# A chain of four transformer layers on one core: the front's engine orders written anew

**Profiler page.** The page is one execution under the profiler, slowest core; times in us unless marked ns, Lnnn a source line. Parts: engine busy times, 40 slices in busy tenths (PEclk is TensorE's granted clock), DMA queues, the critical chain, the costliest instruction groups (busy, mean ns, idle before and its releaser), DMA issues. The chain is left out here.

```text
span 2148.0 us, 47850 instructions
## 1 busy us (share of the span) xinstructions
PE 2027.3 (94%) x19010; PEld 1699.1 (79%) x19010; DVE 1398.8 (65%) x2966; ACT 930.2 (43%) x2620; POOL 823.8 (38%) x1235
## 2 busy tenths in 40 slices
...
## 3 DMA queue, kind: packets, MB, share of 16 engines
...
## 5 line engine op out<-in xcount | busy, mean ns | idle before, releaser
L2088 PE MATMUL l2a_ps_y<-l_wo,l2a_oT 128*128 128x256 f32 x1024 | 242.3, 379 | 2.4 <-ACT l2a_oT L1695 2.4
L2088 PEld LDWEIGHTS l2a_ps_y<-l_wo,l2a_oT 128*128 128x128 f32 x1024 | 189.4, 190 | 25.7 <-ACT l2a_oT L1695 2.7
L1724 ACT ACTIVATE l2a_exps<-l2a_ps_s,l2a_shift 128x65 f32<-128x65 f32 x512 | 156.5, 327 | 0.8 <-DVE l2a_shift L1787 0.8
L1695 ACT ACTIVATE l2a_oT<-l2a_ps_o 128x512 f32<-128x512 f32 x128 | 69.5, 595 | 189.1 <-PE l2a_ps_o L2073 189.1
L1719 ACT ACTIVATE l2a_fifth_v<-l2a_ps_r 128x256 f32<-128x256 f32 x64 | 24.6, 384 | 266.8 <-PE l2a_ps_r L1976 266.8
L1724 ACT ACTIVATION_READ_ACCUMULATOR l2a_exps<-l2a_ps_s,l2a_shift 128x1 f32 x512 | 112.1, 219 | 0.0
L1834 DVE TENSOR_TENSOR l2a_v<-l2a_ps_r,l2a_second_sum_v 128x256 f32<-128x256 f32 x64 | 27.2, 425 | 119.6 <-POOL l2a_second_sum_v L1539 119.6
L1976 PE MATMUL l2a_ps_o<-late,shared 128*128 128x256 f32 x384 | 95.3, 384 | 2.4 <-DVE l2a_h_half L1862 1.8
L1976 PE MATMUL l2a_ps_r<-shared,late 128*128 128x256 f32 x384 | 95.3, 384 | 0.7 <-DVE l2a_second_sum_v L1828 0.7
L1793 DVE TENSOR_TENSOR l2a_probs<-l2a_exps,l2a_inv_sum 128x256 f32<-128x256 f32 x128 | 92.5, 723 | 4.4
L1539 POOL TENSOR_TENSOR l2a_third_sum_k<-l2a_second_sum_k,l2a_third_sum_k 128x256 f32<-128x256 f32 x64 | 47.8, 746 | 123.9 <-DVE l2a_second_sum_k L1828 123.9
...
## 6 DMA issues: line engine op xcount, KB each, us to landing
...
```

What stands on the lines that cost most here:

```text
L1695: nc.scalar.activation(oT[u][:].rearrange("d e n t -> d (e n t)"), o_bank[u][:], ACT.Copy).then_inc(o_ready, 1)
L1724: last = nc.scalar.activation(exps[e][:, m, :], score_bank[e][:, m * KEYS:(m + 1) * KEYS], ACT.Exp, bias=shift[e][:, m:m + 1], scale=scale ...
L2088: nc.tensor.matmul(y_bank[r][:, u * DIM:(u + 1) * DIM], oT[u][:, r, h], wo[:, 2 * p + h, :], start=(p == 0 and h == 0 and u == 0), stop=Fa ...
```

**Old kernel.**

| | before |
|---|---|
| time, median of 3 | 2149.61 us |
| profiled execution, its own time | 2149.92 us |
| its span in the profile | 2148.0 us |
| PE busy | 2027.3 us (94%) |
| PE busy in the first 700 us | 650.03 us |
| DVE, ACT, POOL busy in the first 700 us | 494.27, 316.61, 89.99 us |
| granted clock of PE, mean | 0.979 |

**Reference program.**

```python
def _L0(x, ctx):                       # the decoder layer, 16 heads of 16
    h = layernorm(x)
    x = x + attention(h @ w_qkv, causal/self mask) @ w_ao
    h = layernorm(x)
    x = x + attention(h @ w_q, ctx @ w_kv, cross mask) @ w_co
    h = layernorm(x)
    return x + gelu_tanh(h @ w1 + b1) @ w2 + b2

def _L1(ctx, latents, key_mask):       # the resampler; latents is _L0's result
    src = concat(ctx, latents)         # 128 keys per sequence
    out = latents + attention(latents @ q_w, src @ kv_w, key_mask) @ out_w
    return out + gelu_tanh(rmsnorm(out) @ mlp_w1 + b1) @ mlp_w2 + b2

x = _L3(_L2(_L1(ctx, _L0(x, ctx), key_mask), ctx), ctx)   # _L2: two wide attentions and an MLP; _L3: recurrent
```

**Patch.** The five order strings of the front are replaced. No turn is added or left out on any engine, and no function is altered. The first lines of each, and the part of ScalarE's order with jobs 8 to c:

```diff
 TENSOR_ORDER = """
-xt0:0 kk0:0 ct:0 qq0:0 vv0:0 ss0:0 kk1:0 ct:1 xt0:1 kk0:1 qq0:1 xt0:2 vv0:1 kk0:2 ss0:1 ct:2 kk1:1 qq0:2 tp00:0 tp01:0
-tp02:0 tp03:0 vv0:2 at00:0 at01:0 vv1:0 ss0:2 ta0:0 kk1:2 yy0:0 tp00:1 tp01:1 tp02:1 tp03:1 at00:1 at01:1 xt1:0 vv1:1
+xt0:0 kk0:0 ct:0 qq0:0 ct:1 ss0:0 xt0:1 kk1:0 xt0:2 qq0:1 kk0:1 ct:2 vv0:0 ss0:1 vv0:1 kk0:2 tp00:0 tp01:0 tp03:0 qq0:2
+tp02:0 kk1:1 at01:0 vv0:2 ss0:2 vv1:0 at00:0 tp03:1 tp02:1 tp01:1 ta0:0 kk1:2 yy0:0 tp00:1 at01:1 at00:1 vv1:1 xt1:0
...
 VECTOR_ORDER = """
-la0:0 lb0:0 la0:1 la0:2 lb0:1 ke0:0 lb0:2 ce:0 mk00:0 mk01:0 mk02:0 ke1:0 ce:1 mk03:0 sh0:0 ke0:1 sj00:0 sj01:0 ke0:2
-mk00:1 ce:2 mk01:1 mk02:1 ke1:1 mk03:1 sh0:1 pt01:0 sj00:1 pt03:0 no00:0 sj01:1 no01:0 mk00:2 mk01:2 mk02:2 mk03:2
+la0:0 lb0:0 la0:1 lb0:1 la0:2 ce:0 ke0:0 lb0:2 ce:1 mk00:0 mk02:0 mk01:0 mk03:0 ke1:0 sh0:0 ke0:1 sj00:0 mk02:1 sj01:0
+mk03:1 mk00:1 mk01:1 ke0:2 pt03:0 sh0:1 pt01:0 sj00:1 ke1:1 sj01:1 mk03:2 mk01:2 mk02:2 no01:0 no00:0 ce:2 mk00:2 pt03:1
...
 SCALAR_ORDER = """
-he0:0 qe0:0 ve0:0 he0:1 qe0:1 he0:2 ex00:0 ve0:1 ex01:0 qe0:2 pt00:0 pt02:0 ve0:2 ex00:1 ex01:1 ve1:0 ae0:0 pt00:1
+he0:0 qe0:0 he0:1 he0:2 qe0:1 ve0:0 ex00:0 ex01:0 pt00:0 ve0:1 pt02:0 qe0:2 ve0:2 ex00:1 ex01:1 pt02:1 ve1:0 ae0:0
...
-Ex00:9 Ge0:8 Ex01:9 Ge1:8 ae1:7 Ge2:8 Ge3:8 Le:a Ex10:9 Qe:b he2:7 Pt00:9 Pt02:9 Ex11:9 Ve1:a ge0:7 ge1:7 ge2:7 ge3:7
-Pt10:9 Pt12:9 Ex00:b Qe:a Ex01:b Ve0:a Ae:9 Ex10:b Ex11:b Pt00:b Pt02:b Pt10:b Le:c Ve1:c He:9 Pt12:b Ve0:c Ex00:a
-Ge0:9 Ex01:a Ge1:9 Ge2:9 Ge3:9 Ae:b Pt00:a Pt02:a Ex10:a Le:e Pt10:a Qe:c Ex11:a Ve1:e He:b Ve0:e Pt12:a Ge0:b Ex00:c
+Qe:8 ex11:6 ae0:7 pt12:6 ve1:7 Ex01:8 Ex00:8 ae1:6 Ve0:8 he1:7 Pt02:8 Pt00:8 qe1:7 Le:9 he2:6 Ve1:9 Ex10:8 ge0:6 ge1:6
+Qe:9 ge2:6 ge3:6 Ex11:8 ex10:7 Pt12:8 Pt10:8 ex11:7 Ae:8 pt10:7 pt12:7 Le:b Ve1:b Ve0:9 He:8 Ge0:8 Ve0:b ae1:7 Ge3:8
+Ge1:8 Ge2:8 Ex01:9 Ex00:9 Le:a Qe:b Pt02:9 he2:7 Ex11:9 Pt00:9 Ve1:a ge1:7 ge0:7 ge3:7 ge2:7 Ex10:9 Pt12:9 Ex00:b Pt10:9
+Ex01:b Pt00:b Qe:a Ae:9 Pt02:b Ve0:a Ex10:b Ex11:b Le:c Pt10:b Ve1:c He:9 Ge0:9 Pt12:b Ve0:c Ge1:9 Ge2:9 Ge3:9 Ex01:a
...
 POOL_ORDER = """
-rs0:0 rs0:1 rs0:2 rb0:0 rb0:1 rb0:2 rb1:0 rs1:0 rb1:1 rs1:1 rb1:2 rs1:2 rb2:0 rs2:0 rs0:3 rb0:3 rb2:1 rs2:1 rs0:4
+rs0:0 rs0:1 rs0:2 rb0:0 rb0:1 rb1:0 rs1:0 rs1:1 rb0:2 rs1:2 rb2:0 rs2:0 rb1:1 rs0:3 rb1:2 rs2:1 rs0:4 rb2:1 rb2:2 rs2:2
...
 SYNC_ORDER = """
-go:0 lc:3 lx:3 lc:4 lx:4 lx:5 lc:5 lm:3 lm:4 lc:6 lm:5 lc:7 st:0 lx:6 st:1 lx:7 lc:8 st:2 lx:8 lm:6 lc:9 lm:7 lm:8
+go:0 lc:3 lx:3 lm:3 lx:4 lc:4 lc:5 lc:6 lm:4 lx:5 st:0 lc:7 lm:5 lx:6 lc:8 st:1 st:2 lc:9 lx:7 lm:6 st:3 lm:7 lm:8 st:4
```

More of the change, by code:

```diff
@@ L150 @@
 TENSOR_ORDER = """
-xt0:0 kk0:0 ct:0 qq0:0 vv0:0 ss0:0 kk1:0 ct:1 xt0:1 kk0:1 qq0:1 xt0:2 vv0:1 kk0:2 ss0:1 ct:2 kk1:1 qq0:2 tp00:0 tp01:0
-tp02:0 tp03:0 vv0:2 at00:0 at01:0 vv1:0 ss0:2 ta0:0 kk1:2 yy0:0 tp00:1 tp01:1 tp02:1 tp03:1 at00:1 at01:1 xt1:0 vv1:1
-ta0:1 qq1:0 yy0:1 ss1:0 tp00:2 tp01:2 xt1:1 at00:2 qq1:1 tp02:2 tp03:2 ss1:1 at01:2 vv1:2 tp10:0 ta0:2 tp11:0 tp12:0
-yy0:2 at10:0 tp13:0 at11:0 tp10:1 tp11:1 ta1:0 yy1:0 xt1:2 at10:1 tp12:1 qq1:2 tp13:1 ct:3 ss1:2 xt2:0 at11:1 up0:0
-up1:0 up2:0 up3:0 dn0:0 dn1:0 ta1:1 dn2:0 ct:4 dn3:0 xt0:3 tp10:2 yy1:1 kk0:3 qq0:3 tp11:2 tp12:2 tp13:2 at10:2 xt2:1
@@ L156 @@
[L156 to L175, removed]
@@ L176 @@
-Up0:e Tp03:d Up1:e Up2:e Dn0:e Ss0:f Dn1:e Dn2:e Up3:e Tp10:d Tp11:d Tp12:d Dn3:e Tp13:d At0:d Ss1:f At1:d Tp00:f
-Tp01:f Tp02:f Ta:d Tp03:f Yy:d At0:f Tp10:f Tp11:f Tp12:f Tp13:f At1:f Xt:d Ta:f Up0:d Yy:f Up1:d Dn0:d Up2:d Xt:f
-Dn1:d Dn2:d Up3:d Up0:f Dn3:d Up1:f Dn0:f Dn1:f Up2:f Up3:f Dn2:f Dn3:f
+xt0:0 kk0:0 ct:0 qq0:0 ct:1 ss0:0 xt0:1 kk1:0 xt0:2 qq0:1 kk0:1 ct:2 vv0:0 ss0:1 vv0:1 kk0:2 tp00:0 tp01:0 tp03:0 qq0:2
+tp02:0 kk1:1 at01:0 vv0:2 ss0:2 vv1:0 at00:0 tp03:1 tp02:1 tp01:1 ta0:0 kk1:2 yy0:0 tp00:1 at01:1 at00:1 vv1:1 xt1:0
@@ new lines @@
+ta0:1 qq1:0 yy0:1 ss1:0 vv1:2 tp01:2 tp00:2 tp02:2 xt1:1 tp03:2 qq1:1 at00:2 ss1:1 at01:2 tp13:0 tp12:0 ta0:2 tp11:0
+at11:0 yy0:2 tp10:0 at10:0 ta1:0 tp10:1 tp11:1 yy1:0 xt1:2 tp13:1 tp12:1 ct:3 qq1:2 at10:1 xt2:0 ss1:2 at11:1 up0:0
+up2:0 up1:0 dn0:0 ta1:1 up3:0 ct:4 dn1:0 dn2:0 dn3:0 tp12:2 xt0:3 tp13:2 yy1:1 kk0:3 qq0:3 tp11:2 tp10:2 xt2:1 at11:2
+ss0:3 at10:2 up2:1 up1:1 up0:1 ta1:2 kk1:3 dn0:1 up3:1 tp00:3 dn1:1 dn2:1 tp01:3 tp02:3 xt0:4 dn3:1 tp03:3 qq0:4 yy1:2
+kk0:4 ct:5 vv0:3 ss0:4 xt2:2 at00:3 at01:3 up0:2 kk1:4 up1:2 up2:2 ta0:3 dn0:2 xt0:5 dn1:2 up3:2 dn2:2 dn3:2 qq0:5 yy0:3
@@ new lines @@
+kk0:5 vv1:3 ss0:5 tp00:4 xt1:3 tp01:4 kk1:5 tp03:4 qq1:3 tp02:4 vv0:4 ss1:3 vv0:5 at01:4 at00:4 vv1:4 tp01:5 tp00:5
+ta0:4 tp03:5 tp02:5 yy0:4 at00:5 tp11:3 at01:5 tp10:3 vv1:5 ta0:5 tp13:3 tp12:3 at10:3 at11:3 xt1:4 yy0:5 ta1:3 qq1:4
+yy1:3 xt1:5 ss1:4 ct:6 qq1:5 xt2:3 up0:3 up2:3 up3:3 up1:3 dn0:3 ss1:5 dn1:3 xt0:6 tp11:4 dn2:3 tp10:4 tp13:4 tp12:4
+qq0:6 at10:4 dn3:3 at11:4 kk0:6 ta1:4 vv0:6 tp11:5 tp10:5 ct:7 yy1:4 at10:5 ss0:6 xt2:4 kk1:6 up2:4 up3:4 up0:4 up1:4
+dn0:4 tp13:5 tp12:5 dn1:4 tp00:6 dn2:4 tp01:6 tp03:6 at11:5 xt0:7 tp02:6 at00:6 at01:6 ta1:5 dn3:4 ta0:6 qq0:7 yy1:5
@@ new lines @@
+kk0:7 Lt:8 yy0:6 ss0:7 kk1:7 xt2:5 vv1:6 up0:5 up2:5 xt1:6 up1:5 up3:5 dn0:5 dn1:5 qq1:6 tp01:7 tp00:7 tp03:7 tp02:7
+Ct:8 ss1:6 dn2:5 dn3:5 vv0:7 Kk:8 Vv1:8 tp10:6 tp11:6 Qq:8 at00:7 Ss0:8 at10:6 at01:7 tp13:6 tp12:6 ta0:7 vv1:7 at11:6
+yy0:7 Ss1:8 ta1:6 Vv0:8 Tp01:8 Tp00:8 yy1:6 xt1:7 Tp03:8 Tp02:8 Ct:9 qq1:7 At0:8 Lt:9 ss1:7 xt2:6 Vv1:9 up0:6 Qq:9 up1:6
+up3:6 up2:6 dn0:6 Tp10:8 dn1:6 Tp11:8 Tp12:8 Tp13:8 dn2:6 At1:8 tp11:7 dn3:6 Ta:8 tp10:7 Kk:9 Lt:b tp12:7 Yy:8 Ct:b
+Ss0:9 Vv1:b at10:7 Vv0:9 tp13:7 Xt:8 Vv0:b at11:7 Up0:8 ta1:7 Up3:8 Up1:8 Up2:8 Dn0:8 Ss1:9 Dn1:8 Dn2:8 Dn3:8 Tp03:9
@@ new lines @@
+Lt:a Tp01:9 yy1:7 Tp02:9 Tp00:9 Ct:a Qq:b Kk:b xt2:7 Vv1:a up3:7 up1:7 up0:7 up2:7 dn0:7 Ss0:b dn1:7 Tp11:9 Tp12:9 dn2:7
+dn3:7 Tp13:9 Tp10:9 At0:9 Ss1:b At1:9 Qq:a Tp00:b Kk:a Tp02:b Ta:9 Vv0:a Ct:c Tp01:b Yy:9 Lt:c Tp03:b Tp10:b Vv1:c Ss0:a
+Vv0:c Xt:9 Tp11:b At0:b Tp13:b Up0:9 Tp12:b Up3:9 Up1:9 Up2:9 At1:b Ss1:a Dn0:9 Dn1:9 Dn2:9 Ta:b Tp01:a Tp03:a Dn3:9
+Lt:e Tp02:a Tp00:a Tp11:a Yy:b Ct:e Kk:c Qq:c Xt:b Tp10:a At0:a Ss0:c Vv1:e Up0:b Tp12:a Tp13:a Vv0:e Up3:b At1:a Up2:b
+Up1:b Ta:a Dn0:b Dn1:b Lt:d Ss1:c Dn2:b Dn3:b Ct:d Tp01:c Yy:a Kk:e Vv1:d Tp03:c Tp00:c Qq:e Tp02:c Xt:a Vv0:d Ss0:e
@@ new lines @@
+At0:c Tp10:c Tp12:c Tp11:c Qq:d Tp13:c Up0:a Up1:a Up3:a Up2:a At1:c Ss1:e Dn0:a Dn1:a Dn2:a Tp03:e Tp02:e Tp01:e Tp00:e
+Ta:c Dn3:a Lt:f Kk:d Tp11:e Tp12:e Tp10:e Tp13:e Ct:f Yy:c At0:e Ss0:d At1:e Xt:c Vv1:f Ss1:d Vv0:f Up1:c Ta:e Up3:c
+Qq:f Up2:c Up0:c Yy:e Kk:f Dn0:c Dn1:c Tp01:d Tp00:d Tp03:d Xt:e Tp02:d Dn2:c Dn3:c Up0:e Up2:e Up1:e At0:d Ss0:f Dn0:e
+Tp10:d Up3:e Dn1:e Tp11:d Tp13:d Tp12:d Dn2:e Ss1:f At1:d Tp00:f Tp02:f Tp03:f Ta:d Dn3:e Tp01:f Yy:d Tp12:f Tp13:f
+Tp10:f Tp11:f At0:f Xt:d At1:f Up0:d Ta:f Up2:d Yy:f Up1:d Dn0:d Dn1:d Dn2:d Xt:f Up3:d Up0:f Dn3:d Up1:f Dn0:f Dn1:f
@@ L179 @@
+Up2:f Up3:f Dn2:f Dn3:f
 """
 VECTOR_ORDER = """
-la0:0 lb0:0 la0:1 la0:2 lb0:1 ke0:0 lb0:2 ce:0 mk00:0 mk01:0 mk02:0 ke1:0 ce:1 mk03:0 sh0:0 ke0:1 sj00:0 sj01:0 ke0:2
-mk00:1 ce:2 mk01:1 mk02:1 ke1:1 mk03:1 sh0:1 pt01:0 sj00:1 pt03:0 no00:0 sj01:1 no01:0 mk00:2 mk01:2 mk02:2 mk03:2
-ke1:2 re0:0 pt01:1 la1:0 no00:1 pt03:1 lb1:0 sh0:2 no01:1 sj00:2 sj01:2 re0:1 la1:1 mk10:0 mk11:0 lb1:1 pt01:2 mk12:0
-mk13:0 no00:2 sh1:0 pt03:2 sj10:0 sj11:0 mk10:1 no01:2 mk11:1 mk12:1 pt11:0 mk13:1 sh1:1 re0:2 no10:0 sj10:1 pt13:0
@@ L186 @@
[L186 to L205, removed]
@@ L206 @@
-Mk12:d Re:e Mk13:d La:e Sh10:d Lb:e Sh11:d Yo:c Pt01:d Ke:f Pt03:d Mk00:f Mk01:f Mk02:f Mk03:f Sh00:f Sh01:f Pt11:d
-Yo:e Pt13:d No0:d Mk10:f Mk11:f Mk12:f No1:d Mk13:f Pt01:f Sh10:f Pt03:f Re:d Sh11:f La:d Pt11:f Pt13:f Lb:d No0:f
-No1:f Re:f La:f Lb:f wv:0 wt:0 ws:0 Yo:d wn:0 Yo:f
+la0:0 lb0:0 la0:1 lb0:1 la0:2 ce:0 ke0:0 lb0:2 ce:1 mk00:0 mk02:0 mk01:0 mk03:0 ke1:0 sh0:0 ke0:1 sj00:0 mk02:1 sj01:0
+mk03:1 mk00:1 mk01:1 ke0:2 pt03:0 sh0:1 pt01:0 sj00:1 ke1:1 sj01:1 mk03:2 mk01:2 mk02:2 no01:0 no00:0 ce:2 mk00:2 pt03:1
@@ new lines @@
+pt01:1 ke1:2 re0:0 la1:0 no01:1 no00:1 lb1:0 sh0:2 sj00:2 sj01:2 re0:1 mk12:0 mk11:0 la1:1 mk10:0 pt01:2 mk13:0 lb1:1
+sh1:0 pt03:2 sj10:0 mk11:1 mk10:1 mk13:1 sj11:0 mk12:1 no00:2 no01:2 pt13:0 sh1:1 no11:0 pt11:0 re0:2 sj10:1 no10:0
+la1:2 sj11:1 pt11:1 lb1:2 re1:0 la2:0 ce:3 pt13:1 lb2:0 la0:3 mk10:2 mk12:2 no11:1 mk13:2 mk11:2 no10:1 sh1:2 sj10:2
+sj11:2 lb0:3 ce:4 yo:0 re1:1 la2:1 pt13:2 lb2:1 ke0:3 pt11:2 mk02:3 mk03:3 mk01:3 mk00:3 no11:2 no10:2 sh0:3 sj00:3
+sj01:3 la0:4 ke1:3 lb0:4 yo:1 pt03:3 pt01:3 re1:2 la2:2 ke0:4 ce:5 lb2:2 la0:5 mk00:4 mk01:4 mk03:4 no00:3 mk02:4 no01:3
@@ new lines @@
+sh0:4 lb0:5 sj00:4 sj01:4 ke1:4 yo:2 re0:3 la1:3 ke0:5 lb1:3 mk00:5 mk01:5 mk02:5 mk03:5 pt01:4 sh0:5 pt03:4 ke1:5
+sj00:5 mk13:3 mk12:3 mk10:3 mk11:3 sj01:5 no01:4 no00:4 sh1:3 pt01:5 sj10:3 pt03:5 no00:5 re0:4 sj11:3 no01:5 la1:4
+pt11:3 pt13:3 lb1:4 no10:3 no11:3 re0:5 la1:5 lb1:5 re1:3 la2:3 ce:6 lb2:3 mk11:4 mk10:4 mk12:4 mk13:4 sh1:4 la0:6
```

(32 more changed lines are left out.)

23 lines of the change are left out of this document (17 added, 6 removed).

**After the run.** Faster: a run takes 1.3% less time than it did.

| | before | after |
|---|---|---|
| time, median | 2147.2 us | 2117.27 us |
| ratio of the two | | 0.9867, 95% interval 0.9838 to 0.9896 |
| profiled execution, its own time | 2149.92 us | 2117.08 us |
| its span | 2148.0 us | 2115.2 us |
| end of TensorE's work of the front | 688.73 us | 661.40 us |

The change is a gain of some 1.3%, about 28 us. One run of the kernel before took 11209.56 us: it is in the median above and is left out of the ratio. The spans of the two traces differ by 32.8 us, 27.3 us of them in the front, that is the first two layers. The other 5.5 us lie behind it, in a program that did not change: the same 12354 matmuls are 5.55 us shorter there. Among the profiles of this study that part took from 1451.4 to 1459.4 us.

The account below looks back on a forecast made before the run. Only TensorE's idle time and low-clock stretches in the front could be won, a prize of 50 us; 3 us for table loads, 4 for fill, 3 for drain and clock make 10 us, giving 2140 us, range 2122 to 2157.

Parts of the forecast that it names:

- The fill: Pipeline start, 40 to 100 us: TensorE idles 15.4 us, but VectorE, busy 53.9 of 60 us, limits the gain to 4 us.
- The drain and its clock: End of the front, 650 to 660 us at granted clock 0.52: denser order gives up to 5 us, counted 3 with clock.
- Fewer table loads on the path: ScalarE in the front: some 14 loads of 1283 ns, 18 us, go; mostly slack, so 3 us counted.
- The slower end: Start of TensorE's list, DMA still full: VectorE starts some 10 us later, about 2160 us; chance 0.04 of over 2% slower.

**Why the prediction was wrong.**

The forecast was 2140 us, a gain of 10 us; measured were 2117.27 us, ratio 0.9867 (0.9838 to 0.9896). The kind of gain was foreseen, idle time of TensorE in the front (the first two layers, 689 of 2148 us) and stretches at a low clock; its size was not.

**Main cause.** The new orders take waiting out of the start and the end of the front, and less is lost to the lower clock. With the new orders in the first 290 us alone the kernel took 2121.55 us, with the new ones behind 290 us alone 2134.75 us. In the front as a whole TensorE's idle time fell from 46.73 to 30.95 us, and its busy time, for the same 6656 matmuls, from 642.00 to 630.45 us; the stretches below full clock cost 13.3 us before and 3.4 us after.

**The fill, 4 us, because VectorE is the limit from 40 to 100 us: the step that failed.** VectorE was the busiest engine of the start, but the conclusion didn't follow. From 40 to 100 us it was 90% busy, which leaves 6.1 us, and I took that stretch for the whole start. As long as VectorE is the limit, what an order can win is its idle time from zero up to a given piece of work. Up to the second residual addition of job 0, VectorE did 83.2 us of work in 107.7 us before and 82.4 us in 97.2 us after: its idle time went from 24.6 to 14.7 us. Of the 24.6 us, 14.8 lay before 40 us, 6.1 from 40 to 100 us and 3.6 behind 100 us. Of the 14.7 us, 11.1 lay before 40 us and 3.6 from there to the end of that work. So in the stretch that I read the new orders won 2.5 us, a few microseconds as I had said; 3.7 us came ahead of it and 3.6 us behind it. My term was 4 us; the start gave 10.5 us by 108 us. A further 5.8 us came by 300 us, which I had not counted at all: TensorE's idle time in that stretch fell from 8.5 to 5.3 us and its busy time from 183.5 to 180.9 us. With the new orders in the first 100 us alone the lead stopped at 7.4 us, so those later microseconds are won where they appear.

**The drain and its clock, 3 us: mis-sized.** With the new orders only behind 290 us the front ended 11.5 us earlier, 9 us of it in the last 115 us. TensorE's idle time there fell from 4.3 to 1.4 us, its waits of 1.20, 1.09 and 1.02 us for the exponentials and evictions of the last job to 0.55 us and less. The stretch at 0.52 is gone, which gives 4.2 us more. These are 7.1 of the 9 us; why the matmuls are 2 us shorter besides is not shown. The Trainium skill (TensorE: Matmul & The Clock Gate, What's actually happening) says that the monitor which sets the clock runs freely and does not reset when a kernel starts. The traces are in line with it: with the old order in the drain, the same pieces with the same waits of 1.20, 1.09 and 1.02 us ran at a mean clock of 0.68 before, and at 1.00 in a kernel that came to them 16 us earlier. So the 4.2 us are not owed to the new order of the drain alone.

**Fewer table loads on the path, 3 us: nothing.** The count of 14 fewer loads of 1283 ns was right. With the Gelu replaced by a plain eviction, so that all loads of the front but the first were gone, the old orders took 2147.89 us, ratio 0.9994 (0.9977 to 1.0011), and the new ones 2117.91 us, ratio 0.9853 (0.983 to 0.9876). ScalarE is busy for 313 of 689 us, and its loads lie in its slack. The Trainium skill (ScalarE: Activation LUTs, What ACT_TABLE_LOAD costs) states about 1283 ns for a load; the trace agrees with 1283. The rule of the same page of the Trainium skill (Rules for kernel authors) to group functions by table set saved engine time here and no time of the kernel.

**The slower end, in which the second context transpose ahead of the first scores delays VectorE by some 10 us: the opposite.** From 20 to 30 us TensorE was busy for 9.67 us where it had been for 7.13, VectorE for 9.93 where 8.44, and the first residual addition of job 0 ended 3.2 us earlier.

**VectorE and GpSimd in each other's way** had no term in the sum, rightly as to its size: over the front VectorE's 887 instructions took 490.4 us before and 487.2 us after. GpSimd's new order matters all the same: with its old order back alone the kernel took 2130.11 us. There it stood 16.73 us before a buffer that was still to be stored, with a layer norm's root behind it that TensorE waited 5.48 us for, and behind that wait 258 matmuls ran at a mean clock of 0.85 that ran at full clock with GpSimd's new order. I had not asked which queue could hold back the others.

What stays open: which of the orders of TensorE, VectorE and ScalarE makes the start, and why new orders in the first 100 us alone kept about 3 us less than all of them together had by then.
